# One product of 128 columns of zeros between the two products of the last tile of every Gram row

## The diff under test

A tile of zeros in bf16 is made once by VectorE. In `gram`, between the two products of the last tile (t = 3), one matmul takes these zeros as both operands and adds its 128 columns to the first quarter of bank 3. That is one more product in each of the 64 rows, and its operands are always ready. The wait ahead of the first products of the kernel counts the new memset as well.

```diff
+        zeros = buf("zeros", [P, P], BF16)
...
                 nc.vector.memset(idle_tile[:], 0.0).then_inc(idle_filled, 1)
+                nc.vector.memset(zeros[:], 0.0).then_inc(idle_filled, 1)
...
+                def pace(t):
+
+                    nc.tensor.matmul(banks[t][:, 0:P], zeros[:], zeros[:], start=False, stop=False,
+                                     skip_group_check=True)
...
                             nc.tensor.matmul(banks[t][:], left, xn_lo[:, s, j, :], start=start, stop=False,
                                              skip_group_check=True)
+                            if t == NT - 1:
+                                pace(t)
                             a, b = HH[t]
...
-                pe.wait_ge(idle_filled, 1)
+                pe.wait_ge(idle_filled, 2)
```

## The program it belongs to

```python
# x: (64, 128, 512) float32; xn = transpose(x, (2, 0, 1)), so N = 512, B = 64, L = 128
x_norm = xn / maximum(norm(xn, axis=-1, keepdims=True), 1e-12)
mean_sim = einsum('nbl,mbl->nm', x_norm, x_norm) / B      # 512 x 512, the Gram products
k = max(int(N * 0.3), 1)                                  # the k best of every row, without itself
A = where(mask, mean_sim, 0)
An = dinv[:, None] * A * dinv[None, :]
out = einsum('sd,sbl->dbl', An, einsum('nbl,lo->nbo', xn, weight)) + bias
x = layernorm(x + out)                                    # then a second layer: graph kernels of l and g
x = layernorm(x + L1_gnn(x, adj, ...))
```

## Where the time went without the edit

| What | Value |
|---|---|
| Measured time, median of 3 (lowest to highest) | 324.68 us (324.15 to 325.45) |
| Profiled execution, slowest core (core 3) | span 322.7 us |
| Spans of the 8 cores | 319.6 to 322.7 us |
| Mean granted TensorE clock, die 0 and die 1 | 0.866 and 0.868 |
| TensorE busy (PE) | 295.8 us, 92% |
| VectorE busy (DVE) | 234.4 us, 73% |
| ScalarE busy (ACT) | 154.3 us, 48% |
| Products of 512 columns in the Gram stage (L366) | x256, 108.6 us, 450 ns of one |
| Products of 256 columns (L369 and L374) | x256 and x64, 78.5 and 19.7 us, 307 and 308 ns |
| First and last of L366 | 18.4 and 153.2 us |

### Its profile

How to read it: one execution, slowest core, us unless ns; L and a number is a source line. 1 busy time by engine, 2 the same in 40 slices (tenths; PEclk the granted TensorE clock), 3 DMA queues, 4 the chain that set the end, 5 groups by cost and what they waited for, 6 DMA issues and landing times.

```text
span 322.7 us, 4102 instructions; the slowest of 8 cores (319.6 to 322.7 us)
## 1 busy us (share of the span) xinstructions
PE 295.8 (92%) x1512; PEld 252.0 (78%) x1512; DVE 234.4 (73%) x408; ACT 154.3 (48%) x250; POOL 72.2 (22%) x65
## 2 busy tenths in 40 slices
PE   7896969999999999999995968889999999999992
PEld 6885858999999999988564868657788898797871
DVE  1486986898789794830499995993879728477984
ACT  4156654663556222320657553462446623554874
POOL 2000130541306040000556430735100011030330
PEclk9596676888888888888887698999999999999997
DMA  8593599899500000000400000000400000000033
GB/s 220 170 274 118 181 290 317 291 288 367 229 2 0 0 2 0 0 2 0 130 2 2 1 0 2 2 0 0 117 16 0 2 0 0 2 0 1 3 130 130
DMA packets 7174, 26.56 MB, mean 82 GB/s; under 512 B 1008, under 2 KB 1136, under 8 KB 6000
## 3 DMA queue, kind: packets, MB, share of 16 engines
q1 hardware_dynamic: 7152, 26.28, 25.5%
HBM read 24.18 MB, written 2.10 MB: 81 GB/s over the span
## 4 chain that ended last, share of the span: by engine, by line
PE 32%; DVE 15%; issue 3%; ACT 1%; DVEq 0%; ACTq 0%
PE bank L1054 7%; PE bank L1056 7%; PE bank L1055 7%; DVE left L797 2%; PE bank L525 1%; DVE w_rows L803 1%; DVE work L698 1%; PE bank L557 1%; PE bank L558 1%; PE bank L559 1%; PE bank L1081 1%; DVE left L744 1%; PE bank L1062 1%; DVE top L786 1%; DVE above L739 1%
## 5 line engine op out<-in xcount | busy, mean ns | idle before, releaser
L366 PE MATMUL bank<-xn_lo,xn_hi 128*128 128x512 f32 x256 | 108.6, 450 | 3.8 <-DVE xn_lo L324 3.8
L369 PE MATMUL bank<-xn_hi 128*128 128x256 f32 x256 | 78.5, 307 | 0.0
L366 PEld LDWEIGHTS bank<-xn_lo,xn_hi 128*128 128x128 f32 x256 | 57.2, 224 | 12.7 <-DVE xn_lo L324 4.5
L278 ACT ACTIVATE xn_hi<-xn 128x1024 fp32r<-128x1024 f32 x32 | 33.7, 1057 | 54.7 <-DVE xn L317 30.2
L369 PEld LDWEIGHTS bank<-xn_hi 128*128 128x128 f32 x256 | 57.8, 226 | 0.0
L317 DVE TENSOR_TENSOR xn<-x_ring,bank 128x1024 f32<-128x1024 f32 x32 | 37.6, 1214 | 11.4 <-PE bank L354 11.4
L238 POOL TENSOR_TENSOR sq<-sq 128x1024 f32<-128x1024 f32 (+1 forms) x12 | 25.1, 2088 | 89.9 <-DVE sq L238 89.4
L324 DVE TENSOR_TENSOR xn_lo<-xn,xn_hi 128x1024 fp32r<-128x1024 f32 x32 | 39.8, 1259 | 7.3 <-ACT xn_hi L278 7.3
L263 ACT ACTIVATE sq<-x_ring 128x2048 f32<-128x2048 f32 (+1 forms) x17 | 30.4, 1802 | 8.8 <-DMA x_ring<-in_x 8.7
L238 DVE TENSOR_TENSOR sq<-sq 128x2048 f32<-128x2048 f32 (+2 forms) x14 | 20.7, 1486 | 6.6 <-ACT sq L263 6.6
L374 PE MATMUL bank<-xn_hi 128*128 128x256 f32 x64 | 19.7, 308 | 0.0
(11 more groups left out here) (273 smaller groups left out, 644.8 us busy)
## 6 DMA issues: line engine op xcount, KB each, us to landing
x_ring<-in_x SPq DMA_DIRECT2D x6, 2048.0 KB, 13.5
x_ring<-in_x SPq DMA_DIRECT2D x3, 1024.0 KB, 8.8
x_sb<-in_x_own SPq DMA_DIRECT2D x8, 256.0 KB, 8.2
out<-raw_o SPq DMA_DIRECT2D x8, 256.0 KB, 2.0
x_ring<-in_x SPq DMA_DIRECT2D x2, 512.0 KB, 4.7
raw_l<-in_L_gnn_W_lang SPq DMA_DIRECT2D x1, 1024.0 KB, 15.0
raw_g<-in_L_gnn_W_grav SPq DMA_DIRECT2D x1, 1024.0 KB, 15.5
raw_v<-in_L_gnn_W_V SPq DMA_DIRECT2D x1, 1024.0 KB, 17.3
```

The lines of the kernel that those rows point to most:

```text
L278: nc.scalar.activation(xn_hi[:, s, :, :], xn[:, s, :, :], ACT.Copy).then_inc(hi_ready, 1)
L366: nc.tensor.matmul(banks[t][:], left, xn_lo[:, s, j, :], start=start, stop=False, skip_group_check=True)
L369: last = nc.tensor.matmul(hh(banks, t).rearrange("p (m n) -> p m n", n=P), left, blocks[:, a:b + 1:b - a, :], start=start and t in (0, 2), ...
```

## Measured

New time over old: 1.0247, so slower.

The changed kernel takes 332.60 us (median of 4; 332.13 to 333.47) against 324.59 us (median of 4; 324.15 to 325.45) for the kernel before on the same chip. The ratio is 1.0247 with a 95% interval of 1.0225 to 1.0270: 8.0 us slower. The profiled execution, on core 3 as before, spans 330.9 us instead of 322.7, and the mean granted clock of the two dies is 0.869 and 0.867, against 0.866 and 0.868 before. In one of the four executions 4 of the 8 cores had a mean clock of 0.94 to 0.95 and were done after 314.8 to 316.2 us; the time is that of the slowest core and stayed the same.

The account below looks back on a forecast made before the run. TensorE, never waiting from about 54 to 153 us, was taken to bound the Gram stage. The added products cost 3.5 to 7.7 us, taken as 4.6 us, giving 329.3 us, within 319.5 to 332.

Parts of the forecast that it names:

- What bounds the kernel: Gram stage, about 54 to 153 us: TensorE never waits at a clock of 0.81, so its products set the stage's end.
- The count: Gram stage: about 53 of the 64 rows fall into the stretch without waits; the earlier ones partly fall into waits.
- What one product costs: Each added 128-column product in the Gram rows: at least 0.066 us; in all 3.5 to 7.7 us, taken as 4.6 us.
- the upper bound of one product: Added Gram product: 0.12 us, as a product of eight columns, if the next weight load no longer hides behind it.
- The other side, the clock: Gram stage: less work per row may keep the clock at 1.00, rows 1.60 us, about 318.5 us; 3 chances in 10.
- VectorE: Gram stage: close behind TensorE, busy 17.84 of 20 us; its load would cap what a higher clock can bring.

## Looking back

### Why the prediction was wrong

**The direction was right and the size too small.** Forecast were 329.3 us, a range of 319.5 to 332, and 62% for slower. Measured were 332.6 us against 324.59: 8.0 us slower instead of 4.6, just above the range.

**What bounds the kernel: right.** The prediction said that TensorE never waits from about 54 us to the end of the Gram stage (the 64 rows of nine products each), and that the loss of every row there reaches the end. It did: the two kernels were level at 52.7 us, the last Gram product started 8.07 us later (161.57 instead of 153.50 us), and the whole span was 8.2 us longer. The count was right too: 53 rows forecast, 54 found. That the rows ahead of 52.7 us cost nothing in the end was in part luck: the slowest core was 1.0 us behind at 47.4 us and made it up because its clock left 0.50 about 2.3 us earlier than in the kernel before, and no run shows that the change did that. Over all eight cores the mean span grew by 9.2 us.

**What one product costs: the step that failed.** The prediction put it between the price of its columns, 0.066 us, and a bound of 0.12 us for a next weight load that doesn't hide, and took 4.6 us in all, near the lower end and 0.087 us in each of 53 rows, with no reason for that end. In the trace a row went from 1.72 to 1.87 us, and 8.0 us over 54 rows is 0.148 us each. This is the main cause of the result: the added product takes a place in the stream, and that place has a floor which its 128 columns don't reach. The runs show it at a clock of 1.00, where a row takes 1.53 us without the product. With 32, 128 or 256 columns of bf16 zeros it took 1.65 us each time (1.645 for 32), and with 128 or 256 columns of fp32r zeros 1.63 us each time; a second bf16 product right behind the first added only 0.055 us, its columns. Products of eight fp32 columns have the same floor, 0.101 us at 1.00 and 0.12 us at 0.81. The floor itself is most likely the weight load of the fp32r product behind the added one: four transposes whose loads are recorded as shorter (155 instead of 220 ns) took 0.09 us each at 1.00. No run changed that next load alone, so this last link is inferred.

**Even the upper bound of one product was too low.** The price was 0.148 us where the bound, read from fp32 products, was 0.12. bf16 among fp32r products adds 0.02 us at a clock of 1.00 (1.65 instead of 1.63 us in a row), and at 0.81 a row takes 1.87 us with 128 bf16 columns and 1.85 us with 256 fp32r columns; 128 fp32r columns weren't seen at 0.81. The loads show a likely reason: the bf16 load starts only with its own product, while fp32r zeros are loaded one product ahead. That this late start is all of the 0.02 us wasn't isolated. A fixed cost of changing the type as the main part of the price is refuted: zeros of fp32r, which change nothing over, had 0.10 of the 0.12 us.

**The other side, the clock: it didn't come in the measured comparison, and isn't settled.** The prediction gave 3 chances in 10 that the thinner mix of work would keep the granted clock at 1.00, for about 318.5 us. In the measured comparison it didn't: the profiled executions of both kernels stood at 0.81 from 60 to 80 us, and 28 of the changed kernel's 32 cores had a mean near 0.87. On another chip both kernels ran again side by side, in two sets of runs. First the changed kernel took 332.1 against 324.7 us, with 12 of 40 cores at a mean near 0.95 against 20 of 56; then 333.2 against 324.5 us, with 28 of 48 against 16 of 56. The two sets point opposite ways. One execution of the changed kernel had all eight cores at 1.00 from 60 to 140 us, and the kernel before had none such among 14, which is too few to tell; what decides whether it comes is open. It took 318.8 us, close to the time given for this case, but by luck: a row took 1.65 us there and not 1.60, and the kernel before gains more at the higher clock (311.8 us where it has it) than the 53 x 0.19 = 10 us of the forecast. At equal clock the product lost about 8 us and more either way: 314.9 against 307.0 us near 0.95, 329.7 against 321.1 near 0.87. Twice the columns of zeros kept no more cores up there (16 of 48 against 16 of 56), and with data in place of the zeros it was 10 of 48, which this many executions can't tell apart. On one more chip four kernels with products of zeros had 126 of 128 cores near 0.95 and took 316.6 to 321.8 us, where the kernel before had 36 of 56 cores there and a median of 324.7 us. That is a difference of clock alone: in its one execution with all cores near 0.95 the kernel before took 311.8 us, less than any of the four.

The Trainium skill ("TensorE: Matmul & The Clock Gate", "Seeing it yourself") states a peak-current limit at 13/16 of full speed that all-zero operands don't trip. The 0.81 agrees with its level, and a few zeros among dense products of data didn't lift it in the measured comparison.

**VectorE: right as far as it goes.** It was named as close behind, and it had more room after the change (16.17 instead of 17.84 us busy in 20).

### What to carry to other kernels

Before a small matmul is put into a dense stream, look in the trace for the shortest products with 128-column fp32 or fp32r weights behind them, here eight columns at 0.10 to 0.12 us each: this is the price of a place in the stream, and in this kernel columns below about 256 were already paid for. A bf16 filler among fp32r products paid a little more (0.02 us), and a second filler of bf16 behind the first pays for its columns alone. A filler that is to win back the clock must be measured on more than one chip and core by core, since its price is sure (8 us here) and its gain is not.

### What the runs showed of the hardware that I had not expected

- A product of 32, 128 or 256 bf16 columns ahead of an fp32r product costs the same 0.12 us at a clock of 1.00; fp32r products of 128 and 256 columns cost the same 0.10 us there.
- The floor stretches with the granted clock: products of eight columns take 0.101 us at 1.00 and 0.12 us at 0.81.
- Clocks of cores went in pairs (0 and 1, 2 and 3, 4 and 5, 6 and 7) in every execution: in one execution of the changed kernel cores 0 and 1 had a mean of 0.872 and 0.871 while 2 and 3, on the same die, had 0.947. The Trainium skill ("TensorE: Matmul & The Clock Gate", "Seeing it yourself") states that the limit takes the whole die; these runs show pairs, and the measurement decides.
- All eight cores can run this dense stage at 1.00: one execution of the changed kernel did so from 60 to 140 us, while its profile had 0.81 from 60 to 80 us in the measured comparison.
- The same kernel differed by chip: the kernel before had 36 of 56 cores near 0.95 on one, and 16 and 20 of 56 on another.
- A core at 0.81 in the Gram stage took 321 us and a core at 1.00 there 307 to 308 us with the kernel before: the limit costs about 14 us, more than any of these products did.
